# Second context moved behind q's second product, and q's second turn moved ahead of that attention

### What does this kernel compute?

```python
q = (x @ wq.T + bq).reshape(B, S, H, D)      # B, S = 4, 256; H, D = 32, 16; k and v alike
scores = einsum('bshd,bstd->bsht', q, k) / sqrt(D)
context = einsum('bsht,bstd->bshd', softmax(scores), v).reshape(B, S, E)
x = layernorm(x + context)
base = einsum('bsi,oi->bso', x, W_org)
coeffs = softmax((x.mean(axis=1) @ Wq.T) @ lora_keys.T / sqrt(K))
h = einsum('bsi,eir->bser', x, lora_down)
delta = einsum('be,bser,ero->bso', coeffs, h, lora_up)
out = layernorm(x + base + delta)
```

### What does the change do?

VectorE turns q's second tile before it takes up the second half of the earlier sequence's attention, and TensorE runs q's second product before that half's context, which then stands right in front of the first scores.

```diff
@@ VectorE, step(b)
                 turn_q(b, 0)
                 if b == 1:
                     org_low(0)
                     org_low(1)
+                turn_q(b, 1)
                 add_attention(b - 1, 1)
-                turn_q(b, 1)
                 normalise_x1(b - 1, 1)
@@ TensorE, step(b)
                 project_qk(b, 0, 0)
+                project_qk(b, 1, 0)
                 context(b - 1, 1)
-                project_qk(b, 1, 0)
                 scores(b, 0)
```

### Where does the old version spend its time?

One profiled execution on the slowest core, in us unless ns is written; L12 is line 12 of the kernel. 1 busy time (PEld: TensorE's weight loads), 2 busy tenths in 40 slices (PEclk: granted clock), 3 DMA queues, 4 the chain that ended last, 5 costly groups with the idle time before them and its releaser, 6 DMA issues.

```text
span 196.6 us, 4704 instructions
## 1 busy us (share of the span) xinstructions
PE 186.6 (95%) x1997; PEld 156.6 (80%) x1997; DVE 142.9 (73%) x209; ACT 83.6 (43%) x156; POOL 20.9 (11%) x46
## 2 busy tenths in 40 slices
PE   7998999999899799999999999999999999899990
PEld 7786698778788798877788988877889988689890
DVE  0709819999999896449999774359998899664223
ACT  2736847869363451276314531467206430305000
POOL 8422000000110000110110001011010001310011
PEclk9999999999999999999999999999999999999997
DMA  6996898714532410114125400124032320011011
GB/s 181 307 307 180 198 178 199 221 44 78 210 65 100 126 41 0 53 53 96 18 46 143 143 0 3 53 84 82 3 53 50 124 57 0 0 57 53 0 57 53
DMA packets 19797, 18.27 MB, mean 93 GB/s; under 512 B 5816, under 2 KB 14272, under 8 KB 19776
## 3 DMA queue, kind: packets, MB, share of 16 engines
q1 hardware_dynamic: 19344, 17.42, 34.1%
q10 hardware_dynamic: 432, 0.55, 1.0%
HBM read 11.54 MB, written 2.10 MB: 69 GB/s over the span
## 4 chain that ended last, share of the span: by engine, by line
PE 56%; DVE 25%; ACT 6%; issue 4%; SPq 3%; DMA 3%; ACTq 1%; POOL 1%; POOLq 0%; DVEq 0%
PE ps_lin L770 12%; PE ps_lin L771 12%; PE ps_lin L772 12%; PE ps_att L846 4%; PE ps_turn L770 4%; PE ps_turn L771 3%; PE ps_turn L772 3%; DMA bias<-in_L_attn_bq_dram 3%; DVE q_T L533 2%; SPq L204 2%; DVE row_max L558 2%; PE ps_att L858 2%; DVE v_T L551 2%; DVE w_lo L508 2%; DVE probs L560 2%
## 5 line engine op out<-in xcount | busy, mean ns | idle before, releaser
L770 PE MATMUL ps_lin<-w_hi,feat_hi 128*128 128x512 f32 (+1 forms) x96 | 38.9, 405 | 0.7 <-DVE w_lo L508 0.7
L771 PE MATMUL ps_lin<-w_lo,feat_hi 128*128 128x512 f32 (+1 forms) x96 | 37.5, 391 | 0.0
L772 PE MATMUL ps_lin<-w_hi,feat_lo 128*128 128x512 f32 (+1 forms) x96 | 37.5, 391 | 0.0
L770 PEld LDWEIGHTS ps_lin<-w_hi,feat_hi 128*128 128x128 f32 x96 | 18.0, 188 | 5.6 <-DVE w_lo L508 1.1
L772 PEld LDWEIGHTS ps_lin<-w_hi,feat_lo 128*128 128x128 f32 x96 | 18.0, 188 | 4.2
L771 PEld LDWEIGHTS ps_lin<-w_lo,feat_hi 128*128 128x128 f32 x96 | 18.1, 188 | 3.4
L278 POOL TENSOR_TENSOR var_eps<-moments,eps 128x1 f32<-128x1 f32 x16 | 3.2, 203 | 162.9 <-DVE moments L571 158.2
L770 PE MATMUL ps_turn<-feat_hi,down_hi 128*128 128x256 f32 x64 | 18.4, 288 | 0.2 <-DVE feat_lo L603 0.2
L533 DVE STREAM_TRANSPOSE k_T<-qk_tok 128x1024 f32<-128x1024 f32 x8 | 16.5, 2065 | 2.6 <-ACT qk_tok L345 2.6
L772 PE MATMUL ps_turn<-feat_hi,down_lo 128*128 128x256 f32 x64 | 17.9, 280 | 0.0
L771 PE MATMUL ps_turn<-feat_lo,down_hi 128*128 128x256 f32 x64 | 17.9, 280 | 0.0
(11 more groups left out here) (104 smaller groups left out, 375.2 us busy)
## 6 DMA issues: line engine op xcount, KB each, us to landing
k_diag<-k_T SPq DMA_DIRECT2D x32, 64.0 KB, 2.4
resid<-_attn_hidden_states_dram SPq DMA_DIRECT2D x4, 512.0 KB, 4.4
out_dram<-tok SPq DMA_DIRECT2D x7, 256.0 KB, 2.0
v_diag<-v_T SPq DMA_DIRECT2D x26, 68.0 KB, 2.4
x_in<-_attn_hidden_states_dram SPq DMA_DIRECT2D x3, 512.0 KB, 3.9
w_raw<-in_L_attn_wk_dram SPq DMA_DIRECT2D x4, 256.0 KB, 4.0
w_raw<-in_L_attn_wq_dram SPq DMA_DIRECT2D x4, 256.0 KB, 5.6
w_raw<-in_L_attn_wv_dram SPq DMA_DIRECT2D x4, 256.0 KB, 6.5
```

What stands on the lines that cost most here:

```text
L770: nc.tensor.matmul(out, left[0], right[0], start=first, stop=False, skip_group_check=seeded)
L771: nc.tensor.matmul(out, left[0], right[1], start=False, stop=False, skip_group_check=seeded)
L772: return nc.tensor.matmul(out, left[1], right[0], start=False, stop=last, skip_group_check=seeded)
```

### How fast was the old version?

| quantity | value |
|---|---|
| time, median of 3 runs | 200.3 us (198.25 to 200.6) |
| the profiled execution's own time | 198.4 us |
| its span in the profile | 196.6 us |
| TensorE products (PE) busy | 186.6 us, 95% |
| VectorE (DVE) busy | 142.9 us, 73% |
| ScalarE (ACT) busy | 83.6 us, 43% |
| GpSimd (POOL) busy | 20.9 us, 11% |
| the chain that ended last | PE 56%, DVE 25%, ACT 6% |

### What was predicted before the run?

VectorE was taken to set the pace as much as TensorE in the steps touched. Losses of 0.93, about 0.4 and about 0.4 us made +1.8 us on 200.3 us; with some given back, 201.8 us was expected, range 199.3 to 203.4 us.

### Did it help?

New time over old: 1.0165, so slower.

| quantity | before | after |
|---|---|---|
| time, median | 200.05 us (198.25 to 200.6, 4 runs) | 202.95 us (202.53 to 203.63, 4 runs) |
| ratio after / before, 95% interval | | 1.0165 (1.0105 to 1.0225) |
| profiled execution | 198.4 us, span 196.6 us | 202.5 us, span 200.7 us |

The account below looks back on a forecast made before the run.

Parts of the forecast that it names:

- The wait, 0.93 us, read from another place: VectorE, normalising right behind the moments: must wait for GpSimd's inverse deviation, 0.93 us as at the output's normalising.
- The turn itself would not wait: q's second turn on VectorE: ScalarE's copy would end near 97.2 us, about when VectorE arrives at 97.25 us.
- The first step pays in full: First step: TensorE already waits 0.90 us for VectorE before the gate scores, so the whole 0.93 us is paid.
- The second step: Second step: 0.93 us less the 0.5 us TensorE has in hand before hidden, about 0.4 us lost.
- The third step: Third step: repeats the second, about 0.4 us lost.
- The sum: All three steps together: +1.8 us on 200.3 us, some given back, so near 201.8 us.
- The small gain on TensorE: TensorE no longer breaks a run of projections for a context, giving back some of the loss; no separate size given.
- The way to a time no slower: One switch between projections and context saved per step, plus a shorter GpSimd answer, offset the wait: time stays 200.0 us.

### Why the forecast of a small loss was right, and which term was too small

**The main cause.** Taking q's second turn ahead of the attention removed the one operation (1.25 us) that had stood between the moments of the layer norm and the normalising that needs GpSimd's inverse deviation. VectorE now waits 0.93 to 0.94 us for GpSimd in each of the three steps, and TensorE waits for VectorE; the kernel went from 200.05 to 202.95 us. With the normalising alone taken a little further back, behind work that doesn't need GpSimd, the changed kernel took 199.36 us instead of 202.95 us; the kernel before, run beside it, took 200.06 us. With that wait alone put into the kernel before, by swapping the turn and the normalising, it took 203.03 us against 199.56 us.

**The wait, 0.93 us, read from another place.** The forecast took its size from the output's normalising, where VectorE already waited for the same two GpSimd operations. It was 0.93 to 0.94 us in every step: right.

**The turn itself would not wait.** The forecast said that q's second product, now a context of 1.16 us earlier, would be copied out just as VectorE gets there. In the first profile of the changed kernel the two turns ran back to back, with the copy done 0.1 us ahead. In a second profile of it the copy came later, and in the second step the turn and all behind it started 0.2 us later. With VectorE's part of the change alone, and the context still ahead of q's second product, the turn waited 1.15 us and the kernel took 205.1 us. So it was right in the main, with next to no margin.

**The first step pays in full.** Forecast 0.93 us, since TensorE waited for VectorE there already; the two profiles of the changed kernel show 0.93 and 1.00 us. Right, though the near agreement is in part chance: in the first profile VectorE was 1.02 us behind at the row maximum that follows, and the v turns behind it happened to take 0.08 us less than before.

**The second step was mis-sized.** Forecast was 0.93 us less about 0.5 us that TensorE had in hand, some 0.4 us; measured are 0.83 and 0.95 us. The forecast charged VectorE with the wait alone. Counted from the step's first k turn, the last low half of x1 ended at 20.44 us before (108.44 - 88.00) and at 21.59 us after (112.48 - 90.89), so VectorE lost 1.15 us and not 0.93. Of these, 1.01 us lie at the normalising (0.94 us from the end of the moments, and 0.07 us by which the operation behind them used to start ahead of that end), 0.04 us behind it, and 0.11 us in the v turns. TensorE had 0.44 us in hand by the timeline, where hidden starts at 108.88 us; the forecast took 0.5 us from the chain, whose row starts where the gate scores end, at 108.95 us. With the 0.05 us that the released product started after its releaser this makes 1.15 - 0.44 + 0.05 = 0.76 us at hidden's first product. In the second profile it is 0.95 us, 0.19 us more, which is the late start of q's second turn there. A thin reserve has to be subtracted from the whole delay, not from the wait alone.

**The third step came out by luck.** Forecast 0.4 us, as a repeat of the second; from its first k turn to the end of the kernel 0.38 and 0.46 us were measured. But at hidden's first product it lost 0.77 us, as the second step did, so the term was too small here too. The last part of the kernel gave some of it back, which the forecast did not have: VectorE's 0.55 us of waiting for ScalarE behind the last low half was gone, and TensorE, which waits for VectorE before the last turn of x1 in either kernel, waited 0.68 us there instead of 0.97 us.

**The sum.** The three are 2.14 and 2.41 us against the 1.8 us forecast. With something given back the forecast came to 201.8 us; measured are 202.95 us, inside its range of 199.3 to 203.4 us and near the upper end.

**The small gain on TensorE** that the forecast allowed for exists but brings nothing in the changed kernel: in the second step TensorE is through with the second scores 0.19 us earlier (20.10 us after the first k turn instead of 20.29 us), and then waits 0.45 us for VectorE. With TensorE's part alone the time was that of before, ratio 0.9975 (0.9941 to 1.0009). The way to a time no slower that the forecast named needed a shorter answer of GpSimd, and there was none.

**What stays open.** The medians differ by 2.9 us in both comparisons (202.95 against 200.05 us, and 202.44 against 199.56 us when both were run again), the profiled steps by 2.14 and 2.41 us; the remaining 0.5 to 0.8 us are not accounted for. The start-up is the likeliest place, but only profiled executions show it. In the seven profiles the first k turn, ahead of all that differs, starts anywhere from 43.11 us to 45.07 us, and it starts the later, the later TensorE could take up the last piece of k's weight: 43.11 us for 7.30 us (the kernel before), 43.82 for 7.83 (normalising taken later), 44.33 for 8.12 (the wait alone put into the kernel before), 44.90 for 8.29 (TensorE's part alone), 45.00 for 8.58 and 45.07 for 8.61 (the changed kernel). Only VectorE's part alone stands out, 44.38 for 7.65, and there TensorE then waited 0.78 us for a load of x. TensorE's part alone has the time of the kernel before and yet a late start, so a late start is not the change's alone. Whether the changed kernel starts late more often was not tried. The granted clock does not single it out: its mean was 0.990 over eight runs of the changed kernel and 0.992 over 26 runs of the kernel before, and in the first profile of the changed kernel it fell only in the start-up, ahead of the new waits.

On the wait itself the Trainium skill, "TensorE: Matmul & The Clock Gate", section "Architectural detail: the array is 16× 32×32, not 1× 128×128", states that VectorE's and ScalarE's queues are strict first in, first out. The trace agrees: the row maximum, whose scores were long made, started only when the normalising ahead of it had waited its 0.93 us.

### What carries over to other kernels?

An operation that seems only to be in the way may be covering another engine's answer; before moving it, see what follows it in its new absence, and whether that needs a result of a helper engine. Where an order is to be kept, put something of at least the answer's length behind the producer: a row maximum of 1.19 us did here. Price a delay where the next engine waits, with the whole shift and the reserve left at that place, and follow it to the end of the kernel: a later wait may take some of it back.

### What did the runs show of the hardware?

An addition and a power of a single column took GpSimd 0.19 and 0.55 us, but cost VectorE 0.93 us of standing still.

After some waits TensorE's clock fell, after others of the same length it did not. With the wait put into the kernel before, TensorE waited 1.40 us ahead of the first step's gate scores and 0.24 us ahead of hidden, and the granted clock then read 0.79, 0.50 and 0.86 in three windows of 2 us (0.50 is 1.2 GHz, 1.00 is 2.4 GHz); hidden took 7.45 us instead of 5.90 us. In the changed kernel the same waits, 1.41 and 0.24 us, were followed by a clock of 1.00. In all, the profiles have six waits of 1.31 to 1.41 us ahead of gate scores, each followed by one of 0.24 or 0.25 us ahead of hidden; the clock fell after two of them. No run shows what makes the difference. The Trainium skill, "TensorE: Matmul & The Clock Gate", section "Part 1: The HAM clock gate (the "warmup" mystery)", describes a gate that passes half the pulses when the array has been idle and all of them when it has been busy; the two levels agree with the 0.50 and 1.00 of these windows. Here the array had been idle only for the 1.40 and 0.24 us named above.

Loads issued at the same times did not land at the same time. In all seven profiles the four loads of k's weight, 256 KB each, were issued from 1.18 to 3.25 us; TensorE took up the last piece at 7.30 us in one and as late as 8.61 us in another.
